# Weights of eight experts: one load of all into each next expert's place, and a partition maximum by TensorE

### What does this kernel compute?

```python
q, k, v = jnp.split(jnp.einsum('bnd,ed->bne', x, W_qkv), 3, axis=-1)
q, k = jax.nn.relu(q) + EPS, jax.nn.relu(k) + EPS
kv = jnp.einsum('bnd,bne->bde', k, v)
z = 1.0 / (jnp.einsum('bnd,bd->bn', q, k.sum(axis=1)) + EPS)
attn = jnp.einsum('bnd,bde,bn->bne', q, kv, z)
x = _layernorm(x + jnp.einsum('bne,fe->bnf', attn, W_out) + b_out)
logits = jnp.einsum('btd,ed->bte', x, router_w)       # E = 8 experts
top_vals, top_idx = jax.lax.top_k(logits, 2)
top_w = jax.nn.softmax(top_vals, axis=-1)
h = jnp.square(jax.nn.relu(jnp.einsum('nd,edh->enh', xf, w1)))   # w1: 8 x 256 x 512
y = jnp.einsum('enh,ehd->end', h, w2)                            # w2: 8 x 512 x 256
x = _layernorm(x + the two chosen y, weighted by top_w)
```

### What does the change do?

All experts are loaded without a wait for a staging place: expert e, as f32, into the place of the prepared weights of expert e + 1, the last one into the rows of the last two groups. VectorE takes the maxima of expert g in group g; in group g + 1 TensorE transposes them, VectorE reduces them along the row, cuts them to a power of two and spreads them on a diagonal, TensorE multiplies that by ones, and VectorE forms the scale; ScalarE and GpSimd make the parts in group g + 2. The rounding of expert e overwrites the place where expert e - 1 was staged, and so waits for the low part of expert e - 1. The last two experts' parts are made beside the second sequence. `make_m` no longer waits for the low parts. The setup weights that lay in experts' places move into a part of the buffer of the queries that is written later.

```diff
...
-        ST2 = [STG[:, :, :].rearrange("p k (a d) -> p (k a) d", d=D), X[:, (B * NG - 2) * GT:B * NG * GT, 0:D]]
+        STL = X[:, (B * NG - 2) * GT:B * NG * GT, 0:D]
...
-        RVO = W1w[:, (E - 1) * EWw:E * EWw].rearrange("p (a d) -> p a d", a=4)
+        RVO = Qb[:, T + T // 2:T + T // 2 + 4 * D].rearrange("p (a d) -> p a d", a=4)
...
-        WOT = W2w[:, (E - 1) * EWw:(E - 1) * EWw + DC * DR].rearrange("p (c d) -> p c d", c=DC)
+        WOT = Qb[:, 3 * T // 4 + D:3 * T // 4 + D + DC * DR].rearrange("p (c d) -> p c d", c=DC)
...
-        LB = W2w[:, (E - 2) * EWw:(E - 2) * EWw + 2 * D].rearrange("p (n c k) -> p n c k", n=2, c=DC)
+        LB = Qb[:, T + T // 2 + 4 * D:T + T // 2 + 6 * D].rearrange("p (n c k) -> p n c k", n=2, c=DC)
...
+        XR1 = XR[:, 1, :, :].rearrange("p t e -> p (t e)")
+        ONEROW, DG, AMT, AM = XR1[0:4, 0:P], XR1[0:4, P:P + 4], XR1[0:4, P + 4:P + 7], XR1[:, P + 8:P + 8 + 2 * E]
...
+        def staged_of(e, k):
+
+            if e == E - 1:
+                return STL[:, 4 * k:4 * k + 4, :].rearrange("p (c a) d -> p c a d", c=(DC, HC)[k])
+            home = (W1w, W2w)[k][:, (e + 1) * EWw:(e + 2) * EWw]
+            return home.rearrange("p (c a d) -> p c a d", c=(DC, HC)[k], d=D)
+
+        def parts_of(e, k):
+
+            W = (W1, W2)[k]
+            return staged_of(e, k), *(W[:, e, :, s, :].rearrange("p c (a d) -> p c a d", d=D) for s in range(2))
+
+        def maxima_of(g):
+
+            return slice(2 * g - 2, 2 * g if g < NG - 1 else 2 * E)
...
+            def load_expert(e):
+                for k, w in ((0, w1_in), (1, w2_in)):
+                    C = (DC, HC)[k]
+                    staged = staged_of(e, k)
+                    if e == E - 1:
+                        for c in range(C):
+                            sp.dma_start(staged[:, c, :, :], w[e, c * P:(c + 1) * P, :].rearrange("p (a d) -> p a d", d=D)).then_inc(s_w[e], 16)
+                    else:
+                        sp.dma_start(staged.rearrange("p c a d -> p c (a d)"), w[e, :, :].rearrange("(c p) h -> p c h", p=P)).then_inc(s_w[e], 16)
+
...
-            for g in range(2, 4):
-                sp.dma_start(X[:, g * GT:(g + 1) * GT, 0:D], xf[:, g * GT:(g + 1) * GT, :]).then_inc(s_x[g], 16)
-
...
+            for g in range(2, NG):
+                load_x(g)
+                load_expert(g - 1)
+            load_expert(E - 1)
+            for gi in range(NG, B * NG - 2):
                 load_x(gi)
-            with sp.Fori(1, E // 2) as i:
-                for u in range(2):
-                    load_expert(i * 2 + u, u)
             sp.wait_ge(w_lo, 2 * E)
...
 
 
-            for e in range(E):
-                pool.wait_ge(w_max, e * 2 + 2)
-                nc.gpsimd.partition_all_reduce(AMX[:, :], AM[:, :], P, bass.bass_isa.ReduceOp.absmax).then_inc(w_all, 1)
-                if e >= 1:
...
+            def expert_low(e):
+
                 for k in range(2):
-                    staged, high, low = parts_of(e, e % 2, k)
+                    staged, high, low = parts_of(e, k)
                     pool.wait_ge(w_hi, 2 * e + k + 1)
                     nc.gpsimd.tensor_tensor(low, staged, high, ALU.subtract).then_inc(w_lo, 1)
-            add_bias(NG - 1)
+
+            for g in range(NG):
+                if g >= 2:
+                    expert_low(g - 2)
+                add_bias(g)
+            for e in range(NG - 2, E):
+                expert_low(e)
 
...
+                    if t == 1 and 2 <= gi <= NG:
+                        pe.wait_ge(w_scale, gi - 1)
                     n = 0
...
                 gap(4)
 
+            def prep_gap(g, k):
+
+                own = maxima_of(g)
+                n = own.stop - own.start
+                if k == 0:
+                    pe.wait_ge(w_max, own.stop)
+                    nc.tensor.transpose(PS[0:n, 0, 0:P], AM[:, own], ID[:]).then_inc(w_turn, 1)
+                elif k == 2:
+                    pe.wait_ge(w_diag, g)
+                    pe.wait_ge(k_ev, g * GT + GT)
+                    nc.tensor.matmul(PS[:, 3, 0:n], ONEROW[0:n, :], DG[0:n, 0:n], start=True, stop=True).then_inc(w_all, 1)
+
...
                     else:
-                        project(g, g % 2)
...
-            def expert_part(e, u, k):
-
-                act.wait_ge(w_scale, e + 1)
-                staged, high, low = parts_of(e, u, k)
-                nc.scalar.activation(staged, staged, ACT.Copy, scale=SG[:, 0, k:k + 1]).then_inc(w_scaled, 1)
+            def expert_part(e, k):
+
+                act.wait_ge(w_scale, min(e + 1, NG - 1))
+                staged, high, low = parts_of(e, k)
+                nc.scalar.activation(staged, staged, ACT.Copy, scale=SG[:, 0, 2 * e + k:2 * e + k + 1]).then_inc(w_scaled, 1)
+                if e >= 1:
+                    act.wait_ge(w_lo, 2 * e - 1 + k)
                 act.wait_ge(w_scaled, e * 2 + (k + 1))
                 nc.scalar.copy(high, staged).then_inc(w_hi, 1)
 
...
             sums_part(0)
-            with act.Fori(0, NG // 2) as i:
-                for u in range(2):
-                    expert_part(i * 2 + u, u, 0)
-                    sums_part(i * 2 + (u + 1))
-                    expert_part(i * 2 + u, u, 1)
+            for g in range(NG):
+                if g >= 2:
+                    expert_part(g - 2, 0)
+                sums_part(g + 1)
+                if g >= 2:
+                    expert_part(g - 2, 1)
+            for k in range(2):
+                expert_part(E - 2, k)
 
...
+                if g == 0:
+                    expert_part(E - 1, 0)
...
+                    expert_part(E - 1, 1)
                 if g == MIX:
...
-            def expert_max(e, u, k):
-
-                n = (32, 16)[k]
-                dve.wait_ge(s_w[u][k], n * (e // 2 + 1) if isinstance(e, int) else (e - u) * (n // 2) + n)
-                if k == 0 and not (isinstance(e, int) and e == 0):
-                    dve.wait_ge(w_all, e)
-                V.tensor_reduce(AM[:, k:k + 1], ST2[u][:, 4 * k:4 * k + 4, :], AX.XY, ALU.max, apply_absolute_value=True).then_inc(w_max, 1)
-
-            def expert_scale(e):
-
-                dve.wait_ge(w_all, e + 1)
-                p2 = P2[:, ds(e, 1), :].rearrange("p o k -> p (o k)")
-                V.tensor_scalar(AMX[:, :], AMX[:, :], TINY, None, ALU.max).then_inc(w_step, 1)
-                dve.wait_ge(w_step, e * 3 + 1)
-                V.tensor_scalar(PW[:, :].bitcast(i32), AMX[:, :].bitcast(i32), 0x7F800000, None, ALU.bitwise_and).then_inc(w_step, 1)
-                dve.wait_ge(w_step, e * 3 + 2)
-                V.reciprocal(SG[:, 1, :], PW[:, :]).then_inc(w_step, 1)
-                V.tensor_copy(p2, PW[:, :])
-                dve.wait_ge(w_step, e * 3 + 3)
-                if not (isinstance(e, int) and e == 0):
-                    dve.wait_ge(w_hi, e * 2)
-                V.tensor_scalar(SG[:, 0, :], SG[:, 1, :], 2.0 ** 14, None, ALU.mult).then_inc(w_scale, 1)
-
-            def expert_gap(gi, u, k):
-
-                if k == 0:
-                    expert_max(gi, u, 0)
-                if k == GAP_K2:
-                    expert_max(gi, u, 1)
-                if k == 1:
-                    expert_scale(gi)
-                if k == 4 and isinstance(gi, int):
-                    (setup_after_0, setup_after_1)[gi]()
+            def expert_max(e, k):
+
+                dve.wait_ge(s_w[e], 16 * (DC + HC if e == E - 1 else 2))
+                V.tensor_reduce(AM[:, 2 * e + k:2 * e + k + 1], staged_of(e, k).rearrange("p c a d -> p (c a) d"), AX.XY, ALU.max,
+                                apply_absolute_value=True).then_inc(w_max, 1)
+
+            def expert_power(g):
+
+                own = maxima_of(g)
+                n = own.stop - own.start
+                dve.wait_ge(w_turn, g)
+                V.tensor_reduce(AMT[0:n, 0:1], PS[0:n, 0, 0:P], AX.X, ALU.max).then_inc(w_step, 1)
+                dve.wait_ge(w_step, g * 4 - 3)
+                V.tensor_scalar(AMT[0:n, 1:2], AMT[0:n, 0:1], TINY, None, ALU.max).then_inc(w_step, 1)
+                dve.wait_ge(w_step, g * 4 - 2)
+                V.tensor_scalar(AMT[0:n, 2:3].bitcast(i32), AMT[0:n, 1:2].bitcast(i32), 0x7F800000, None, ALU.bitwise_and).then_inc(w_step, 1)
+                dve.wait_ge(w_step, g * 4 - 1)
+                V.tensor_scalar(DG[0:n, 0:n], ID[0:n, 0:n], AMT[0:n, 2:3], None, ALU.mult).then_inc(w_diag, 1)
+
+            def expert_scale(g):
+
+                own = maxima_of(g)
+                n = own.stop - own.start
+                dve.wait_ge(w_all, g)
+                V.reciprocal(SG[:, 1, own], PS[:, 3, 0:n]).then_inc(w_step, 1)
+                V.tensor_copy(P2f[:, own], PS[:, 3, 0:n])
+                dve.wait_ge(w_step, g * 4)
+                V.tensor_scalar(SG[:, 0, own], SG[:, 1, own], 2.0 ** 14, None, ALU.mult).then_inc(w_scale, 1)
+
+            def expert_gap(g, k):
+
+                if k == GAP_K2 and g >= 1:
+                    expert_power(g)
```

(60 more changed lines are left out.)

### What does the profiler show before the change?

How to read it: one execution, slowest core, us unless ns; L and a number is a source line. 1 busy time by engine, 2 the same in 40 slices (tenths; PEclk the granted TensorE clock), 3 DMA queues, 4 the chain that set the end, 5 groups by cost and what they waited for, 6 DMA issues and landing times.

```text
span 888.1 us, 21513 instructions
## 1 busy us (share of the span) xinstructions
PE 711.7 (80%) x7090; PEld 634.2 (71%) x7091; DVE 588.5 (66%) x1822; ACT 388.2 (44%) x679; POOL 447.4 (50%) x416
## 2 busy tenths in 40 slices
PE   6766656498877988148999998899999999999464
PEld 5655655377666976147999997889999999999342
DVE  5343334368889659648955554456679999899376
ACT  1232222213341105525555554455566676766234
POOL 1233334312231777722477777774556666666332
PEclk9987777689997999669999999999999999999678
DMA  9711111040000222232234444442344544452756
GB/s 282 245 48 48 48 47 48 0 132 1 0 1 1 96 103 97 95 98 73 91 114 153 142 137 141 140 137 92 129 135 151 158 132 140 143 166 91 235 179 205
DMA packets 78208, 99.42 MB, mean 112 GB/s; under 512 B 8635, under 2 KB 68685, under 8 KB 78160
## 3 DMA queue, kind: packets, MB, share of 16 engines
q1 hardware_dynamic: 64432, 63.91, 24.0%
q0 software_dynamic: 13728, 34.91, 10.6%
HBM read 53.65 MB, written 48.03 MB: 114 GB/s over the span
## 4 chain that ended last, share of the span: by engine, by line
PE 41%; POOL 18%; issue 17%; DVE 14%; DMA 5%; ACT 4%; SPq 0%; POOLq 0%; DVEq 0%; ACTq 0%
PE PS L700 17%; PE PS L716 16%; POOL x_slots L440 10%; POOL W L421 3%; PE PS L677 3%; DMA y_rows<-Qb,YID 2%; PE PS L558 2%; POOL y_rows L454 2%; POOL X L409 2%; DMA W<-y_rows 1%; PE PS L574 1%; DVE X L1106 1%; PE PS L774 1%; DMA BB<-in_L_attn_b_out_dram 1%; DVE XT L1031 1%
## 5 line engine op out<-in xcount | busy, mean ns | idle before, releaser
L700 PE MATMUL PS<-Qb,W 128*128 128x128 f16 x3408 | 214.5, 220 | 12.0 <-DVE Qb L1389 7.0
L454 POOL DMA_INDIRECT y_rows<-Qb,YID x142 | 146.9, 1035 | 144.2 <-ACT Qb L882 127.5
L716 PE MATMUL PS<-W,Qb 128*128 x1704 | 209.2, 273 | 5.8 <-DVE Qb L1415 5.8
L700 PEld LDWEIGHTS PS<-Qb,W 128*128 x3408 | 195.9, 98 | 16.1 <-issue 12.6
L716 PEld LDWEIGHTS PS<-W,Qb 128*128 128x128 f16 x1704 | 160.3, 98 | 23.7 <-DVE Qb L1415 7.1
L440 POOL DMA_INDIRECT x_slots<-X,IDX x128 | 129.2, 1009 | 57.6 <-issue 38.7
L862 ACT ACTIVATE Qb<-PS 128x512 f32<-128x512 f32 x142 | 84.7, 596 | 126.8 <-PE PS L700 126.0
L574 PE MATMUL PS<-WKR,XT 128*128 128x264 f32 x384 | 71.6, 356 | 58.0 <-ACT XT L783 38.4
L574 PEld LDWEIGHTS PS<-WKR,XT 128*128 128x128 f32 x384 | 66.2, 253 | 64.6 <-ACT XT L783 40.3
L1389 DVE COPY Qb<-PS 128x512 f16<-128x512 f16 x142 | 60.0, 422 | 77.4 <-PE PS L677 76.5
L1415 DVE TENSOR_TENSOR Qb<-Qb 128x512 f16<-128x512 f32 x142 | 103.6, 730 | 4.9
(11 more groups left out here) (201 smaller groups left out, 983.0 us busy)
## 6 DMA issues: line engine op xcount, KB each, us to landing
Qb<-x_slots SPq DMA_DIRECT2D x71, 260.0 KB
X<-in_L_attn_x_dram SPq DMA_DIRECT2D x16, 512.0 KB, 6.5
KS<-y_rows SPq DMA_DIRECT2D x32, 256.0 KB
W<-y_rows SPq DMA_DIRECT2D x16, 512.0 KB, 5.8
out_dram<-STG SPq DMA_DIRECT2D x8, 512.0 KB, 3.3
out_dram<-KS SPq DMA_DIRECT2D x8, 512.0 KB, 3.4
y_rows<-Qb,YID POOLq DMA_INDIRECT x142
STG<-in_L_ffn_w_dram SPq DMA_DIRECT2D x8, 256.0 KB, 3.6
```

Of the source, the lines that this page charges most:

```text
L454: nc.gpsimd.indirect_dma_start(out=y_rows, out_offset=bass.IndirectOffsetOnAxis(ap=YID[:, j % 16, :], axis=0), in_=YS[:, v, :], in_offset= ...
L700: last = nc.tensor.matmul(PS[:, 2 + v % 4, hc * P:(hc + 1) * P], w1_block(w, c, wp, hc), XTF[:, v % 2, (2 * c + xp) * P:(2 * c + xp + 1) * P],
L716: last = nc.tensor.matmul(PS[:, 6 + v % 2, 0:D], HHL[:, v % 2, hp, c * P:(c + 1) * P], w2_block(w, c, wp), start=(n == 0), stop=(n == 3 * ...
```

### How long did it take before?

| what | value |
|---|---|
| time, median of 3 runs | 888.51 us |
| profiled execution: its own time, its span | 889.66 us, 888.1 us |
| busy TensorE, VectorE, ScalarE, GpSimd | 711.7, 588.5, 388.2, 447.4 us |
| stretch 88.8 to 111.0 us: TensorE busy, granted clock | 14.69 us, 0.73 |
| the same stretch: VectorE, ScalarE, GpSimd busy | 8.82, 5.26, 8.39 us |
| stretch 22.2 to 44.4 us: moved by DMA | 245 GB/s |
| GpSimd's bias adds of successive groups begin at | 67.49, 87.98, 108.73, 130.01, 150.24 us |
| one small VectorE operation on a scale | 0.17 us |
| closing matrix (`make_m`): copy of the sums begins; first projection of sequence 1 begins | 168.46, 177.87 us |

### Did it help?

Run time went down by 4.0%.

The kernel takes 852.53 us, the median of 4 runs (848.91 to 855.57), against 888.37 us for the kernel before (median of 4): a ratio of 0.9604, with a 95% interval of 0.9572 to 0.9636. That is 35.8 us less. The profiled executions took 889.66 and 848.91 us.

A forecast was written before the change was run, and what follows sets the result against it. Weight preparation, with no engine full, was taken to bound the first half. Groups ending at 42.5, plus 75 and 9, start the second half at 127 instead of 178 us: 51 less, 4 back, about 47 less, 842 us (828 to 858).

The forecast's parts named there:

- What sets the round is the preparation of the weights: First half: a group comes every 20.8 us against TensorE's own 10.4, because weight preparation holds it; no engine is full.
- Two groups with setup: Start of the first half: the first two groups, setup included, end near 42.5 us.
- Six more: Rest of the first half's groups: six at about 12.5 us each, taking 75 us.
- The closing matrix: End of the first half, after the groups: takes 9 us, so the second half starts at 127 us instead of 178.
- The last two experts' preparation: Moves into the second half, on mostly idle ScalarE and GpSimd; 4 us of the gain taken back.
- TensorE's new wait for VectorE's last eviction: In each first-half group, the new broadcast matmul waits for the last key tile's eviction, put 1.7 us behind TensorE.
- The way to a slower kernel: Rounding chained to GpSimd's subtraction keeps groups at old length: about 900 us; slower by over 1% given 0.02.

### Why the prediction came out right, and 10 us short

The prediction was about 47 us less, 842 us with 828 to 858 as its range; measured were 852.53, 35.8 less than 888.37.

**The main cause of the gain: GpSimd's reduction over partitions is gone from the round.** A round, in which one group of rows is projected while one expert's weights are prepared, fell from 20.8 to 15.0 us. With the reduction alone left out of the kernel before, and its loads and staging places kept, the round was 12.6 us and the kernel took 835.4 us. With everything else of the change kept and the reduction put back on GpSimd, the groups were 19.9 us and the kernel took 874.1 us. So moving the maxima to TensorE and VectorE is worth 21.6 of the 35.8 us; loading all experts at once and preparing them in three stages brought 14 us without it, and was not what the old round waited for. How much of the new staging is still needed once the reduction is gone is not shown.

**The prediction found the right stage and the right operation, and missed that GpSimd was full.** It held that no engine is full and that "What sets the round is the preparation of the weights": 8.6 us from the end of the second maximum to the reduction's result, passed on through ScalarE's order to TensorE's 7.51 us wait. In fact GpSimd was full. Each reduction took some 14 us of it, in the round looked at 7.6 ahead of the shown 0.37 and 6.8 behind it, and these with 4.24 for the low parts and 2.36 for the bias are the round of about 21 us. The prediction says nothing of the stretch behind the reduction. It also gave the staging a share in the gain ("An expert's scale is used a group later, so neither ScalarE nor TensorE should wait for it."). With the reduction on GpSimd and the scale used a group later, TensorE still waited 7.27 us in a group. The forecast did not suffer, because the change takes the reduction out whichever of the two readings holds.

**The sum, term by term.** Two groups with setup were to end at 42.5 us and ended at 42.0. Six more were to take 75 us and took 90.0. The closing matrix was to take 9 us and took 6.6 (132.05 to 138.69). So the second half started at 138.7 us and not at 127, 39.2 us earlier than before instead of 51. The last two experts' preparation was to take back 4 us: the second sequence took 112.5 us to its first scatter instead of 111.2, so 1.3 us. The groups alone would have made it 857 us, just inside the range; that the other three terms came out 5.5 us better than priced was luck. In the second sequence one part can be seen on the path, ScalarE's scaling and rounding of the last expert ahead of its copies of the transposed rows. TensorE waits 2.57 us behind them, where the kernel before waited 0.39 us at the same place; in the timeline of the kernel after:

```profile
155.49 1.14 ACT L811 ACTIVATE X<-X,SG 128x1024 f32<-128x1024 f32 x1
156.72 1.04 ACT L815 CAST W<-X 128x1024 f16<-128x1024 f32 x1
157.67 1.07 ACT L805 CAST XT<-PS 128x512 fp32r<-128x512 f32 x2
...
159.72 2.03 PE L566 MATMUL PS<-MQ,Qb 128*128 128x265 f32 x8 [2.57 <-DVE XT L1071]
```

**The term that was mis-sized: the group.** "So a group should take about 12.5 us": it was 15.0 on average, 90.0 instead of 75 for six. The prediction had put TensorE's new wait for VectorE's last eviction, at the matmul that spreads the scales over the partitions, at 1.7 us, and nothing for the clock. The wait was 2.5 to 3.3 us in four of the groups, and behind it the granted clock fell; in the one looked at in detail it was 0.50 for about 6 us. What lengthened the wait is a collision: VectorE's product on the diagonal, 0.22 us by itself, ran until GpSimd's subtraction beside it ended, 1.2 to 2.0 us. With this one product moved to ScalarE, and nothing else, the wait was 1.3 us, the clock 1.00, each group 12.0 us, and the time 835.3 us. With the product left on VectorE and only that matmul put one query product later, the time was 835.8 us. So the 12.5 us were a good estimate of what the new order allows, and the collision, by the wait and the clock behind it, cost 17 us.

The Trainium skill, "SBUF — State Buffer", section "Who interferes with whom", states that a VectorE tensor_scalar in a two-port mode and a GpSimd instruction share one pair of ports, that whoever starts first keeps it for the whole instruction, and that ScalarE never waits there. The traces agree, though they do not show the mode of an operation: 1.58 us on VectorE, ending with the GpSimd operation, against 0.29 us on ScalarE beside the same one. VectorE's operations of one element per partition (0.14 us) did not wait.

**The way to a slower kernel** in the prediction, ScalarE's rounding chained to GpSimd's subtraction in the next expert's place, never showed: with the diagonal on ScalarE the groups took 12.0 us, and the chain of parts kept up with them.

### What carries over to other kernels?

An engine with long stretches of "issue" around an operation may be full, not free. If over a whole round none of its idle time is a wait for another engine, test it by putting something small in the operation's place: here that took the round from 20.8 to 12.6 us, and staging the result a group later did not. When an operation is moved between engines, look at what runs beside its new place; a product of four numbers on VectorE cost 17 us here because a GpSimd operation ran beside it while TensorE waited. Price a new wait of TensorE with the clock that follows it, not with its length alone.

### What did the runs show of the hardware?

- A reduction of a 128x2 tile over partitions on GpSimd is shown as 0.37 us and takes 13.1 to 14.7 us of the engine in the groups after the two with setup (7.59 + 0.37 + 6.75 the longest, in the kernel before; 5.86 + 0.37 + 6.85 the shortest, in the kernel after with the reduction put back). What it does in the two stretches is not shown. With a small addition in its place in the kernel before, both are gone.
- The Trainium skill, "GPSIMD Engine Reference", section "When to use GPSIMD", calls GpSimd the only option for a reduction over partitions. Here the measurement differs: for 128x2, TensorE's transpose (0.27 us) and VectorE's reduction along the row (0.27 us) did it, and a matmul (0.35 us by itself) spread the result again.
- A VectorE tensor_scalar from SBUF to SBUF on 2x2 or 128x2 f32 waits for a GpSimd tensor_tensor that runs beside it. The 128x2 one took 2.31 us beside the bias add in the kernel without the reduction, where the same line takes 0.17 us in the kernel before.
- In the first sequence of the kernel after, TensorE's four waits of 2.5 to 3.3 us were followed by a fall of the granted clock (0.79 to 0.89 over these groups, 0.50 for about 6 us in the one looked at in detail). Waits of 1.3 us in every group, with the diagonal on ScalarE, were not (1.00). In between it went either way over the runs: waits of 1.56, 1.89, 1.92, 2.03 and 2.39 us were followed by a fall, waits of 1.54, 1.85, 1.93, 1.96, 2.06 and 2.40 us were not. So the length of one wait did not decide it alone.
